# Decoder layer: the layer norms applied by GpSimd in place of ScalarE

**Profiler page.** How to read it: one execution, slowest core, us unless ns; L and a number is a source line. 1 busy time by engine, 2 the same in 40 slices (tenths; PEclk the granted TensorE clock), 3 DMA queues, 4 the chain that set the end, 5 groups by cost and what they waited for, 6 DMA issues and landing times. The chain is left out here.

```text
span 968.1 us, 17903 instructions
## 1 busy us (share of the span) xinstructions
PE 857.0 (89%) x5232; PEld 512.7 (53%) x5232; DVE 682.6 (71%) x1664; ACT 597.5 (62%) x1355; POOL 249.6 (26%) x245
## 2 busy tenths in 40 slices
PE   4599999999989999999999999986239999989996
PEld 2223335335435444444543533445239999989996
DVE  3678687788777878878878788724646656646776
ACT  3237676676666667576567567665226666668773
POOL 1104211311250260242143030030430000025775
PEclk9679999999999999999999999996559999999999
DMA  3725931224143234134225425010244444434654
GB/s 109 172 49 125 197 102 52 66 67 94 45 131 75 52 118 85 37 102 113 52 78 142 94 73 205 4 45 27 88 130 127 138 132 141 134 120 133 180 181 142
DMA packets 91717, 100.64 MB, mean 104 GB/s; under 512 B 14822, under 2 KB 85606, under 8 KB 91366
## 3 DMA queue, kind: packets, MB, share of 16 engines
q1 hardware_dynamic: 85478, 82.70, 30.9%
q0 software_dynamic: 6144, 16.79, 5.6%
HBM read 59.26 MB, written 39.85 MB: 102 GB/s over the span
## 5 line engine op out<-in xcount | busy, mean ns | idle before, releaser
L1324 DVE TENSOR_REDUCE mneg<-bank 128x1 f32<-128x512 f32 x512 | 335.8, 683 | 110.4 <-PE bank L570 108.5
L1053 ACT ACTIVATE probs<-bank 128x512 f32<-128x512 f32 x512 | 284.3, 602 | 197.2 <-PE bank L625 195.6
L570 PE MATMUL bank<-KS,QS 96*128 96x512 bf16 x512 | 201.9, 396 | 26.1 <-DVE mneg L1324 15.5
L625 PE MATMUL bank<-QS,KS 98*128 98x512 bf16 x512 | 195.1, 384 | 1.9 <-ACT probs L1053 1.5
L638 PE MATMUL bank<-probs,VO 128*32 128x512 f32 x1024 | 136.4, 604 | 6.7 <-ACT o_sb L999 6.1
L625 PEld LDWEIGHTS bank<-QS,KS 98*128 98x128 bf16 x512 | 50.4, 99 | 137.1 <-ACT probs L1053 74.5
L1973 POOL DMA_INDIRECT got<-y_rows,result_now x64 | 71.0, 1109 | 178.7 <-DMA y_rows<-yt 153.1
L570 PEld LDWEIGHTS bank<-KS,QS 96*128 96x128 bf16 x512 | 50.1, 98 | 116.4 <-DVE mneg L1324 79.8
L1918 POOL DMA_INDIRECT x_rows<-xn,rows_i x64 | 66.6, 1041 | 35.7 <-DVE rows_i L1536 19.1
L825 PE MATMUL bank<-w,xT 128*128 x432 | 71.8, 302 | 0.2 <-DVE xT L1723 0.2
L825 PE MATMUL bank<-w,hT 128*128 x432 | 69.3, 295 | 0.1
(11 more groups left out here) (139 smaller groups left out, 1253.2 us busy)
## 6 DMA issues: line engine op xcount, KB each, us to landing
qk_parts<-parts SPq DMA_DIRECT2D x32, 384.0 KB, 2.5
QS<-qk_parts SPq DMA_DIRECT2D x192, 64.0 KB, 3.1
KS<-qk_parts SPq DMA_DIRECT2D x192, 64.0 KB, 3.2
xt<-x_rows SPq DMA_DIRECT2D x72, 128.0 KB, 2.0
y_rows<-yt SPq DMA_DIRECT2D x72, 128.0 KB, 1.9
xs<-in_x SPq DMA_DIRECT2D x8, 512.0 KB, 6.3
x_turned<-xrT SPq DMA_DIRECT2D x8, 512.0 KB, 3.1
xs<-x_turned SPq DMA_DIRECT2D x16, 256.0 KB, 5.1
```

The source lines that it names most:

```text
L570: pe.matmul(bank[4 + n % 2][:], QS[par][0:KS_ROWS, m, q * P:(q + 1) * P], KS[par][0:KS_ROWS, m, :], start=True, stop=True).then_inc(mx_rea ...
L625: pe.matmul(bank[n % NSB][:], KS[par][0:KM_ROWS, h, kb * P:(kb + 1) * P], QS[par][0:KM_ROWS, h, :], start=True, stop=True).then_inc(s_read ...
L1053: act.activation(probs[:, s % 2, j, :], bank[(GH * s + j) % NSB][:], ACT.Exp, scale=HD ** -0.5).then_inc(exp_done, 1)
L1324: dve.tensor_reduce(mneg[:, g % 2, m % GH * TB + q:m % GH * TB + q + 1], bank[4 + n % 2][:], AX.X, ALU.max, negate=True).then_inc(max_done, 1)
```

**Timings so far.**

| | us |
|---|---|
| time, median of 3 | 971.09 |
| the profiled execution's own time | 969.9 |
| its span | 968.1 |
| PE busy over the span | 857.0 (89%) |
| DVE busy | 682.6 (71%) |
| ACT busy | 597.5 (62%) |
| POOL busy | 249.6 (26%) |
| 280 to 355 us, in the attention stage: PE, DVE, ACT, POOL busy | 71.27, 59.66, 49.26, 21.71 of 75.00 |
| 632 to 700 us, in the tail: the same | 40.24, 30.38, 33.46, 19.76 of 68.00 |

**Computes.**

```python
def _layernorm(x, axis=-1, eps=1e-05):
    m = jnp.mean(x, axis=axis, keepdims=True)
    v = jnp.var(x, axis=axis, keepdims=True)
    return (x - m) / jnp.sqrt(v + eps)

x = x + _L0_attn_ref(_layernorm(x, axis=-1), qkv_w, qkv_b, proj_w, proj_b)
x = x + _L0_xattn_ref(_layernorm(x, axis=-1), ctx_1024, ctx_1024)
x = x + _L0_ffn_ref(_layernorm(x, axis=-1), w_router, w1_stack, w2_stack, ws1, ws2)
```

**Modification.** The four applications of each norm leave ACT's program and stand in POOL's, right behind the rstd, as a tensor_scalar with the mean and the rstd as operands for each partition. The offset and its semaphores are gone from DVE; where DVE waited for the offset before it overwrites the statistics, it now waits for the norm. POOL's rest of the work keeps its order.

```diff
         @block.scalar
-            def norm(a):
-                act.wait_ge(offset_done, a + 1)
-                if not (isinstance(a, int) and a == 0):
-                    act.wait_ge(tr_done, KD * a)
-                apart(act)
-                for t in range(TB):
-                    act.activation(xn[0][:, t, :], tile(a, t)[:, 0], ACT.Identity,
-                                   bias=offset[0][:, t:t + 1], scale=rstd[0][:, t:t + 1]
-                                   ).then_inc(norm_done, 1)
...
-                    if prv2 and s == 1:
-                        row_norm(b - 2, 1)
-                    if nxt2 and s == 6:
-                        norm(b + 2)
-                    if prv and s == 10:
-                        row_norm(b - 1, 0)
...
         @block.vector
                 if not (isinstance(a, int) and a == 0):
-                    dve.wait_ge(offset_done, a)
+                    dve.wait_ge(norm_done, TB * a)
...
-            def norm_offset(a):
-                dve.wait_ge(rstd_done, a + 1)
-                if not (isinstance(a, int) and a == 0):
-                    dve.wait_ge(norm_done, TB * a)
-                dve.scalar_tensor_tensor(out=offset[0][:], in0=mv[0][:, :, 0], scalar=-1.0,
-                                         in1=rstd[0][:], op0=ALU.mult, op1=ALU.mult
-                                         ).then_inc(offset_done, 1)
...
         @block.gpsimd
+            def norm(a):
+                pool.wait_ge(rstd_done, a + 1)
+                if not (isinstance(a, int) and a == 0):
+                    pool.wait_ge(tr_done, KD * a)
+                for t in range(TB):
+                    pool.tensor_scalar(xn[0][:, t, :], tile(a, t)[:, 0], mv[0][:, t, 0:1],
+                                       rstd[0][:, t:t + 1], ALU.subtract, ALU.mult
+                                       ).then_inc(norm_done, 1)
+
+            def row_norm(a, r):
+                n = 2 * a + r
+                pool.wait_ge(f_rstd, n + 1)
+                if n > 0:
+                    pool.wait_ge(f_tr, KD * n)
+                if r == 1 and not (isinstance(a, int) and a in (0, B - 1)):
+                    pool.wait_ge(rows_out, 16 * 2 * TB * a)
+                for t in range(TB):
+                    pool.tensor_scalar(normed(a, r)[:, t, :], tile(a, t)[:, 0], mv[1][:, t, 0:1],
+                                       rstd[1][:, t:t + 1], ALU.subtract, ALU.mult
+                                       ).then_inc(f_norm, 1)
...
                     if prv2 and s == 0:
                         row_inverse_std(b - 2, 1)
+                        row_norm(b - 2, 1)
                     if nxt2 and s == 5:
                         inverse_std(b + 2)
+                        norm(b + 2)
                     if nxt2 and s == 7:
                         add_bias(b + 2)
                     if prv and s == 9:
                         row_inverse_std(b - 1, 0)
+                        row_norm(b - 1, 0)
```

More of the change, by code:

```diff
@@ L114, in decoder_layer @@
         rstd = [sb(f"rstd{i}", [P, TB]) for i in range(2)]
-        offset = [sb(f"offset{i}", [P, TB]) for i in range(2)]
         expert_i = sb("expert_i", [1, TILES], I32)
@@ L219, in decoder_layer @@
         tri_set = sem("tri_set"); half_set = sem("half_set"); zeros_set = sem("zeros_set")
-        var_done = sem("var_done"); offset_done = sem("offset_done"); f_offset = sem("f_offset")
+        var_done = sem("var_done");
         ctx_in = sem("ctx_in")
@@ L1087, in batch @@
                         copy_probs(b - 1)
-            act.wait_ge(x_in[0], 16)
-            norm(0)
             act.wait_ge(w_first, 16 * 3)
@@ L1098, in _ @@
                     second_part(0, i - 1)
-            act.wait_ge(x_in[1], 16)
-            norm(1)
             for k in range(KD):
@@ L1111, in _ @@
                 copy_oT(B - 1, k)
-            row_norm(B - 2, 1)
             for k in range(KD):
                 copy_front(B - 2, 1, k)
-            row_norm(B - 1, 0)
             router_exp(B - 2)
@@ L1132, in _ @@
                                ).then_inc(w2_hi, 1)
-            row_norm(B - 1, 1)
             for k in range(KD):
@@ L1373, in row_stats @@
                     dve.wait_ge(f_mv, TB * n)
-                    dve.wait_ge(f_offset, n)
+                    dve.wait_ge(f_norm, TB * n)
                 apart(dve)
@@ L1388, in row_stats @@
                                   ).then_inc(f_var, 1)
[L1390 to L1397, removed]
             def context_max(a):
@@ L1576, in batch @@
                             next(between, None)
[L1577 to L1582, removed]
                         if prv2 and s == 10 and q == 2:
@@ L1613, in _ @@
             finish(stats(0, True))
-            norm_offset(0)
             for i in range(2):
@@ L1627, in _ @@
             finish(stats(1, True))
-            norm_offset(1)
             dve.wait_ge(w_in, 16 * 7)
@@ L1647, in _ @@
             finish(row_stats(B - 2, 1))
-            row_offset(B - 2, 1)
             for i in range(2):
@@ L1651, in _ @@
             finish(row_stats(B - 1, 0))
-            row_offset(B - 1, 0)
             router_logits(B - 2)
@@ L1660, in _ @@
             finish(row_stats(B - 1, 1))
-            row_offset(B - 1, 1)
             finish(send_rows(B - 2))
@@ L1946, in _ @@
             inverse_std(0)
+            norm(0)
             pool.wait_ge(w_in, 16 * 7)
@@ L1949, in _ @@
             inverse_std(1)
+            norm(1)
             add_bias(1)
@@ L1958, in _ @@
             row_inverse_std(B - 2, 1)
+            row_norm(B - 2, 1)
             row_inverse_std(B - 1, 0)
+            row_norm(B - 1, 0)
             row_inverse_std(B - 1, 1)
+            row_norm(B - 1, 1)
             scatter_rows(B - 2)
```

**Outcome.** Run time went up by 2.7%.

The kernel after takes 997.31 us (median of 4 runs, 995.83 to 999.21), beside 971.2 us before in the same session: a ratio of 1.0273, with a 95% interval of 1.0249 to 1.0297. The change costs 26 us; 966 us were forecast.

The account below looks back on a forecast made before the run. TensorE was taken to bound the attention stage. From 971.1 us, 4 us for 21 norms inside the batches and about 1 us for the offsets came off, with the tail nearly nothing, giving 966 us, range 958 to 973.

Parts of the forecast that it names:

- the price of the operation: On GpSimd, one norm application of 128x256 was put at 0.5 to 0.73 us, 2.0 to 2.9 us a norm.
- one norm stood for all: In slot 10, rstd ends at 331.36; GpSimd would end the norm by 334.3, ahead of the transposes.
- the slow side: GpSimd's operation over 1.2 us, or VectorE slowed through SBUF: late norms, queued splits, 0.3 us per norm, 978 us; slower 0.15.
- relieving ScalarE: Inside the batches, about 0.2 us of TensorE gained for each of 21 norms, 4 us.
- the offsets: 24 tiny operations of about 0.14 us removed from VectorE, taken to gain about 1 us.
- GpSimd's longer queue: GpSimd's next splits start some 2 us later and have that room before ScalarE needs them.
- The tail: Two serial norms after the batches, 2.43 us from rstd to transposes, would change by -0.4 to +0.5 us each, nearly nothing.
- Load, the rival: The experiments' rival: GpSimd's extra 118 us costs through its queue or slower VectorE, whichever norm it serves; no chance given.

Follow-up runs that it names:

- the run that held them in the expert stage: The kernel before, ScalarE still applying every norm, GpSimd repeating all 96 operations into an unread tile, plus 36 single operations in the expert stage: 979.43 us, ratio 1.0093.

**Why the prediction was wrong.**

**The main cause.** One application of the norm takes 1.25 us on GpSimd and took 0.59 on ScalarE, so a norm comes 4.94 us after its rstd, and the third norm of each batch is asked for by TensorE earlier than that. TensorE, which bounds the attention stage, stands still at its transposes once in each of six batches: the slot goes from 3.7 to 5.7 us, or more. With the third norm alone given back to ScalarE the kernel took 975.0 us instead of 997.3; with the third norm alone moved to GpSimd the old kernel went from 971.3 to 992.7; with everything on GpSimd but those transposes in a later place it took 982.8.

**The step that failed first: the price of the operation.** The prediction took 0.5 to 0.73 us for it, from the two-input addition of the same size at 729 ns, on the ground that it has only one large input. It measured 1.25 us. Alone, in GpSimd's idle time, it took 1.22 us at 256 elements and 0.80 at 128, which is 3.3 ns for each element more; a copy of 256 took 0.40. So the number of large inputs was no guide. The Trainium skill, "GPSIMD Engine Reference", section 4.1, says of elementwise work on GpSimd that "1-input is roughly line-rate". Its section 3.1 gives 1.03 cycles for an element in the simplest loops (k ≤ 2); at 1.2 GHz that makes an estimate of 0.22 us for 256 elements, without what it takes to start the operation. The trace comes near it for the copy (0.40 us in all) and not for this operation (1.22 us) or for any other subtraction tried (0.85 and more); the measurement decides.

**The second: one norm stood for all.** The prediction read the second norm, in slot 10, where the rstd was ready almost 3 us before ScalarE began, and so there was room. That part held: there the slot became 0.5 us shorter in batches 1 to 5 even at 4.84 us a norm. The third norm had 0.3 us of room between its end at 292.19 and the weight load of its transposes at 292.45. In the kernel before, that norm ended 2.74 us after its rstd; now it ends 4.94 us after it: 2.20 us later, 0.26 of which is room, so 1.94 us of stall, and 1.94 to 1.97 us is what the undisturbed slots grew by.

**The price of the slow side.** It was foreseen that an operation of over 1.2 us would make norms late, at 0.3 us for each of 24 norms, 978 us. The condition came true to the letter, but the price was spread over all norms. Inside batches 1 to 7 lateness costs nothing in the first norm, 0.4 us once in the second (in batch 7), and 1.9 to 5.2 us in each third norm, surcharges included. Two surcharges came on top of the bare stall. In batch 6 the norm also waited 1.63 us for the scatter that had to leave its tile, and TensorE, after standing from 537.8 to 541.1, ran at a lower clock. The stretches of the kernel after, with busy time of PE, PEld, DVE, ACT and POOL, then PE's granted clock, DMA share and GB/s:

```profile
538.00:540.00 2.00, 0.00 (x0) 0.00 (x0) 0.53 (x1) 0.22 (x1) 2.00 (x3) 1.00 0.01 2
540.00:542.00 2.00, 0.92 (x6) 0.64 (x7) 0.00 (x0) 0.00 (x0) 1.02 (x1) 0.90 0.00 0
542.00:544.00 2.00, 2.00 (x8) 1.30 (x7) 1.16 (x3) 1.16 (x3) 0.00 (x0) 0.50 0.00 0
544.00:546.00 2.00, 2.00 (x11) 0.31 (x9) 1.60 (x3) 1.12 (x2) 0.00 (x0) 0.75 0.00 0
```

0.50 is the level of 1.2 GHz, and a matmul of 512 columns that was issued every 0.22 us is issued every 0.43 there. This slot took 8.88 us and not 3.73. In batch 4 the clock also fell to 0.50, from 382 to 384 us, after a stall no longer than the others', and cost 1.6 us.

**What was right.** TensorE bounds the stage, and relieving ScalarE is worth little but something: outside the stalls, batches 1 to 7 became 3.6 us shorter, where 4 us and 1 us for the offsets were forecast. GpSimd's longer queue did not hurt the query and key splits in batches 1 to 7.

**The tail.** The forecast was nearly nothing, -0.4 to +0.5 us for each of two serial norms. It lost 8.9 us: 2.7 at the second norm of batch 7, 4.6 at its third, 1.6 at the third of batch 6. The chain that ended last in the kernel after shows the last one (start, us, what):

```profile
702.04 1.04 POOL rstd L1864
...
703.21 3.21 issue
706.42 3.63 POOL xn L1835 x3
...
710.10 1.98 PE bank L646 x8
```

From the rstd's end to the transposes are 7.0 us, where 2.43 were in the serial norm read before. 2 us of it are a first application that took 3.26 us instead of 1.2. At that moment VectorE did two subtractions of 128x1024 weights with two inputs each, one behind the other, as the timeline shows:

```profile
703.07 2.35 DVE L1599 TENSOR_TENSOR w<-w1raw,w 128x1024 fp32r<-128x1024 f32 x2
703.18 6.86 POOL L1835 TENSOR_SCALAR xn<-xs,mv,rstd 128x256 f32<-128x256 f32 x4
```

The same norm had one slow application in every kernel in which GpSimd computed it: 3.29 us with only the third norm there, 3.26 with the later transposes, 3.19 where GpSimd repeated the norms with nobody waiting. In that last kernel it was the second application that met VectorE's subtractions, and the first, ahead of them, took 1.23 us:

```profile
687.68 1.23 POOL L1913 TENSOR_SCALAR dump<-xs,mv,rstd 128x256 bf16<-128x256 f32 x1
...
688.91 2.36 DVE L1670 TENSOR_TENSOR w<-w1raw,w 128x1024 fp32r<-128x1024 f32 x2
...
689.09 3.19 POOL L1913 TENSOR_SCALAR dump<-xs,mv,rstd 128x256 bf16<-128x256 f32 x1 [0.17 <-POOL dump L1913]
```

Each slow one ended about 1.0 us after VectorE's pair. So the slowness goes with VectorE's two-input subtractions and not with being the first of the four; no run moved these subtractions away, so this was read from the traces and not tried by itself.

**Load, the rival, is real but small.** With all 96 operations repeated on GpSimd and nobody waiting for the result, the kernel took 979.4 us, but batches 1 to 7 lost only 0.9 us of it. VectorE's row maxima were not slowed by GpSimd's work (683 ns before, 682 after). Its casts of the first parts rose from 649 to 760 ns on average, off the path; beside a norm on GpSimd such a cast took 0.41 us, and the long ones (0.80 to 1.28 us) ran beside GpSimd's two-input subtractions of the splits. Where load does cost is batch 0: there the norm of batch 2 stands in GpSimd's order ahead of the last split of batch 1's keys and queries. The timeline of GpSimd in the kernel after:

```profile
87.04 4.84 POOL L1822 TENSOR_SCALAR xn<-xs,mv,rstd 128x256 f32<-128x256 f32 x4
91.85 1.16 POOL L1856 TENSOR_TENSOR parts<-rest,parts 128x512 bf16<-128x512 f32 x1
```

Before, that split ran at 87.43. Its store and all later transfers of the same queue went 4.3 us later (88.76 before, 93.07 after), 2.6 us of which is the later start of the batch, and in slot 10 TensorE waits 2.93 us for a row of maxima from that queue. Batch 0 is 2.6 us longer; with only the third norm on GpSimd it is not. That this order is the cause was read from the traces and not tried by itself, and a kernel with every norm on ScalarE (later transposes, 974.1 us) also had a batch 0 longer by 1.2 us.

**The start.** It is 2.6 us longer. The first transposes begin at 13.12 instead of 11.88 us. Besides, ScalarE loads its table for 1.28 us ahead of its first activation, which was the norm and is now the copy behind the transposes; so the load moved from the time before the norm to the time behind it. The start also varies by a microsecond or two between kernels that don't differ there.

**What to carry to other kernels.**

Before work moves to an idle engine, look up for every single use when its result is ready and when the bounding engine asks for it; the use with the least room sets the price, and here eight of 24 norms made 22 of 26 us. An operation without a row of its own has no known price: a form with fewer large inputs was 1.7 times dearer than one with two, so measure it alone first, or carry the high end through the sum. If a producer has become slower, a later question can be as good as a faster answer: asking for one norm's transposes a slot later won 14.5 us, and left batches 1 to 7 as short as the faster norm did. The tail, where the norms are serial, kept its loss (8.8 us).

**What the runs showed that was not expected.**

GpSimd's time for one operation, by form and elements for each partition, f32 (means of two, in ns, from the run that held them in the expert stage, while VectorE worked):

```
                                             128     256     512
subtract and multiply, two per partition     797    1222    2222
subtract, one per partition                  861     924    1835
subtract and multiply, two constants        1055    1078    1930
subtract, a constant                         529     851    1606
add, two inputs                              461     918    1286
copy                                         290     397     688
```

In the first column the second and third row each hold one slow operation (1.12 us and then 0.60; 1.46 and then 0.65). Both slow ones ran beside two-input subtractions of 128x1024 weights on VectorE, as in the tail; but an operation of the first row also overlapped one for 0.47 us and was not slow, and whether being the first use counts is not shown. At 512 elements the two uses of a form differ by up to 0.29 us. The addition of 256 took 0.72 to 0.73 us in the attention stage. The 36 operations were not free for their neighbour: seven of VectorE's 72 squares (128x256, one input read twice) in the expert stage took 0.53 to 1.55 us, where they took 0.43 on average before.

In the kernel after, TensorE's granted clock fell to 0.50 behind two of the six stalls in the batches. Ahead of one TensorE had stood for 3.3 us, ahead of the other for 1.75 us, no longer than in the four stalls after which it stayed at 1.00. With only the third norm on GpSimd it fell behind stalls of 1.72, 1.75, 1.58 and 2.82 us, and not behind two of 1.75 and 1.74. So the length of the stall alone did not tell.
